# Normalising the attention output on three engines, with a later projection

## What was changed

ScalarE copies the transposed product, 9 columns a head, from PSUM to a new SBUF buffer `o_few`, and this copy is what frees the bank `t1`. VectorE takes the 16 reciprocals a partition from that buffer, some banks later than before. GpSimd forms the product into `o_tok`, under a new semaphore `o_tok_done`: between the two halves of its causal selects, and after both in the step t = 2. The transpose to channels moves from slot 5 to slot 8 of the step t = 1, the projection from slot 8 of that step to slot 0 of t = 2, the copy between them from slot 7 to slot 9, and the addition to `x` from slot 0 to slot 2. In the step t = 2 the transpose to tokens moves from slot 3 to slot 4.

```diff
-        o_rcp = sb("o_rcp", [P, C, HG])
+        o_few, o_rcp = sb("o_few", [P, C, HG, VW]), sb("o_rcp", [P, C, HG])
...
 # TensorE
             def to_channels(half, par):
                 pe.wait_ge(out_taken, 6 * (2 * half + par) + 5)
+                pe.wait_ge(o_tok_done, STEPS * (2 * half + par) + STEPS)
                 transposes(t1, o_tok).then_inc(out_psum, 1)
...
-                behind, out_of = moved(half, par, t, -1), moved(half, par, t, -2)
+                behind, out_of, done = (moved(half, par, t, -n) for n in (1, 2, 3))
...
-                    if k == (3 if t == 2 else 1) and exists(*out_of):
+                    if k == (4 if t == 2 else 1) and exists(*out_of):
                         to_tokens(*out_of)
...
-                    if t == 1 and exists(*out_of):
-                        if k == 5:
-                            to_channels(*out_of[:2])
-                        elif k == 8:
-                            output(*out_of[:2])
+                    if t == 1 and k == 8 and exists(*out_of):
+                        to_channels(*out_of[:2])
+                    if t == 2 and k == 0 and exists(*done):
+                        output(*done[:2])
...
 # ScalarE
+            def take_out(half, par, t):
+                w = 2 * half + par
+                act.wait_ge(out_psum, 6 * w + t + 1)
+                act.wait_ge(o_tok_done, STEPS * w + t)
+                nc.scalar.copy(o_few[:], t1[:, :].rearrange("p (c h v) -> p c h v", c=C, h=HG)[:, :, :, 0:VW]).then_inc(out_taken, 1)
...
+                    if k == (6 if t == 2 else 3) and exists(*out_of):
+                        take_out(*out_of)
...
-                    if k == 7 and t == 1 and exists(*out_of):
+                    if k == 9 and t == 1 and exists(*out_of):
                         take_channels(*out_of[:2])
...
+            take_out(*last_seq, STEPS - 1)
             ffn_head(1, 0, (lambda: None, lambda: take_channels(*last_seq)))
...
 # VectorE
-            def normalised(half, par, t):
-                w = 2 * half + par
-                o = t1[:, :].rearrange("p (c h v) -> p c h v", c=C, h=HG)
-                dve.wait_ge(out_psum, 6 * w + t + 1)
-                nc.vector.reciprocal(o_rcp[:], o[:, :, :, DH]).then_inc(rcp_done, 1)
-                dve.wait_ge(rcp_done, STEPS * w + t + 1)
-                nc.vector.tensor_tensor(o_tok[:, :, HG * DH * t:HG * DH * (t + 1)].rearrange("p c (h d) -> p c h d", h=HG),
-                                        o[:, :, :, 0:DH],
-                                        o_rcp[:].rearrange("p c (h o) -> p c h o", o=1).to_broadcast([P, C, HG, DH]),
-                                        ALU.mult).then_inc(out_taken, 1)
+            def denominators(half, par, t):
+                dve.wait_ge(out_taken, 6 * (2 * half + par) + t + 2)
+                nc.vector.reciprocal(o_rcp[:], o_few[:, :, :, DH]).then_inc(rcp_done, 1)
...
-                    if k == 0 and t == 2 and exists(*done):
+                    if k == 2 and t == 2 and exists(*done):
                         add_output(*done[:2])
...
-                    if k == 1 and exists(*out_of):
-                        normalised(*out_of)
+                    if k == (8 if t == 2 else 5) and exists(*out_of):
+                        denominators(*out_of)
...
 # GpSimd
+            def normalised(half, par, t):
+                pool.wait_ge(rcp_done, STEPS * (2 * half + par) + t + 1)
+                settled(pool)
+                nc.gpsimd.tensor_tensor(o_tok[:, :, HG * DH * t:HG * DH * (t + 1)].rearrange("p c (h d) -> p c h d", h=HG),
+                                        o_few[:, :, :, 0:DH],
+                                        o_rcp[:].rearrange("p c (h o) -> p c h o", o=1).to_broadcast([P, C, HG, DH]),
+                                        ALU.mult).then_inc(o_tok_done, 1)
+
             def select(half, par, t):
+                out_of = moved(half, par, t, -2)
                 for pair in range(2):
+                    if pair and t != 2 and exists(*out_of):
+                        normalised(*out_of)
...
+                if t == 2 and exists(*out_of):
+                    normalised(*out_of)
...
             window(B // 2 - 1, 1, last=True)
+            normalised(B // 2 - 1, 1, STEPS - 2)
+            normalised(B // 2 - 1, 1, STEPS - 1)
```

More of the change, by code:

```diff
@@ L154, in build @@
         pv_psum, pv_taken = sem("pv_psum"), sem("pv_taken")
-        out_psum, out_taken, rcp_done = sem("out_psum"), sem("out_taken"), sem("rcp_done")
+        out_psum, out_taken, rcp_done, o_tok_done = sem("out_psum"), sem("out_taken"), sem("rcp_done"), sem("o_tok_done")
         stored = sem("stored")
@@ L1003, in _ @@
             slot(B // 2, 0, 0)
-            normalised(*last_seq, STEPS - 1)
+            denominators(*last_seq, STEPS - 1)
             ffn_step(1, 0, 0, True, False, (lambda: None, lambda: add_output(*last_seq)))
```

## What the kernel has to compute

```python
def block(x):                                   # x: [8, 512, 128], float32
    x = x + 0.5 * ffn(layernorm(x))             # 8 experts, top 2
    x = x + attention(layernorm(x), Wqkv, Wo)
    x = x + 0.5 * ffn(layernorm(x))
    return x

def attention(x, Wqkv, Wo):                     # H = 16 heads of DH = 8
    q, k, v = split(x @ Wqkv.T)
    q, k = rotary(q), rotary(k)
    scores = einsum("bhqd,bhkd->bhqk", q, k) / sqrt(DH)
    scores = where(causal, scores, -inf)
    attn = softmax(scores, axis=-1)
    return einsum("bhqk,bhkd->bhqd", attn, v).transpose(0, 2, 1, 3).reshape(b, t, d) @ Wo.T
```

## Where the time went without the edit

| what | value |
|---|---|
| time, median of 3 runs | 608.09 us (604.85 to 608.38) |
| profiled execution, its time and its span | 608.06 us, 606.3 us |
| mean granted clock of TensorE | 0.978 |
| TensorE (PE) busy | 564.7 us, 93% |
| VectorE (DVE) busy | 508.4 us, 84% |
| ScalarE (ACT) busy | 366.3 us, 60% |
| GpSimd (POOL) busy | 243.0 us, 40% |
| row maxima on VectorE (L942), four shapes, 512 in all | 237.5 us, mean 518 ns |
| reciprocal on VectorE (L951), from 210 to 450 us | 27 of mean 253 ns |
| copy of the maxima on ScalarE (L697), the same stretch | 27 of mean 246 ns |
| TensorE's weight loads of the projection (L493), idle before them, the same stretch (6 sequences) | 1.4 us, released by ScalarE's copy of the channels (L705) |

### Profiler output for the unedited kernel

One profiled execution on the slowest core, in us unless ns is written; L12 is line 12 of the kernel. 1 busy time (PEld: TensorE's weight loads), 2 busy tenths in 40 slices (PEclk: granted clock), 3 DMA queues, 4 the chain that ended last, 5 costly groups with the idle time before them and its releaser, 6 DMA issues.

```text
span 606.3 us, 15242 instructions
## 1 busy us (share of the span) xinstructions
PE 564.7 (93%) x4144; PEld 356.2 (59%) x4144; DVE 508.4 (84%) x2219; ACT 366.3 (60%) x708; POOL 243.0 (40%) x495
## 2 busy tenths in 40 slices
PE   1999999999966999999999999999988899999997
PEld 1877887788842334434443443444433398888886
DVE  4798889888888999898989989898992278888886
ACT  3555656565522777676767767677666655555552
POOL 2126554665456445444444544444452311111110
PEclk9999999999977899999999999999999999999999
DMA  8941011174381223322331333232000000000001
GB/s 241 208 91 29 25 52 52 44 122 94 91 145 46 62 59 78 81 68 55 81 79 45 76 80 65 55 80 41 2 2 4 1 1 19 18 17 17 17 19 35
DMA packets 26902, 36.33 MB, mean 60 GB/s; under 512 B 6536, under 2 KB 20872, under 8 KB 26632
## 3 DMA queue, kind: packets, MB, share of 16 engines
q1 hardware_dynamic: 24488, 34.70, 24.8%
q10 hardware_dynamic: 2368, 1.12, 0.7%
HBM read 27.01 MB, written 8.39 MB: 58 GB/s over the span
## 4 chain that ended last, share of the span: by engine, by line
PE 64%; DVE 21%; issue 8%; ACT 5%; DVEq 1%; POOL 1%; DMA 1%; ACTq 0%; POOLq 0%
PE bank L347 14%; PE bank L473 9%; PE bank L459 9%; PE bank L439 9%; DVE bank L942 7%; PE bank L333 5%; PE bank L335 4%; PE bank L334 4%; PE bank L312 3%; ACT prob L689 3%; DVE row_max L942 2%; PE bank L483 2%; DVE acc L861 2%; DVE x L861 1%; PE bank L493 1%
## 5 line engine op out<-in xcount | busy, mean ns | idle before, releaser
L942 DVE CUSTOM_DVE_ANT_0 bank<-bank,mask 128x512 f32<-128x512 f32 (+3 forms) x512 | 237.5, 518 | 21.9 <-PE bank L439 20.0
L689 ACT ACTIVATE prob<-bank 128x512 f32<-128x512 f32 x320 | 178.0, 597 | 81.1 <-PE bank L459 76.7
L1093 POOL TENSOR_SCALAR_AFFINE_SELECT prob<-prob 128x256 f32<-128x256 f32 x256 | 99.9, 408 | 143.0 <-ACT prob L689 142.0
L439 PE MATMUL bank<-kst,qst 96*128 96x512 bf16 (+3 forms) x512 | 125.8, 309 | 11.5 <-DVE row_max L942 6.0
L861 DVE SCALAR_TENSOR_TENSOR acc<-bank,weight,acc 128x128 f32<-128x128 f32 x384 | 111.4, 343 | 23.1 <-PE bank L347 20.8
L459 PE MATMUL bank<-qst,kst 128*128 128x512 bf16 (+3 forms) x512 | 124.8, 306 | 5.3 <-ACT prob L689 4.8
L347 PEld LDWEIGHTS bank<-w,hidden 128*128 128x128 f32 x768 | 98.9, 192 | 10.5 <-issue 2.2
L613 ACT ACTIVATE hidden<-bank,b 128x512 f32<-128x512 f32 x96 | 65.9, 691 | 63.9 <-PE bank L335 63.0
L347 PE MATMUL bank<-w,hidden 128*128 128x128 f32 x768 | 103.6, 279 | 0.4 <-DVE acc L861 0.4
L473 PE MATMUL bank<-prob,v_win 128*9 128x512 f32 (+3 forms) x1024 | 93.2, 438 | 0.1
L459 PEld LDWEIGHTS bank<-qst,kst 128*128 128x128 bf16 x512 | 40.7, 98 | 85.0 <-ACT prob L689 58.3
(11 more groups left out here) (101 smaller groups left out, 697.7 us busy)
## 6 DMA issues: line engine op xcount, KB each, us to landing
kst<-qk_parts_dram SPq DMA_DIRECT2D x96, 96.0 KB
qk_parts_dram<-qk_parts SPq DMA_DIRECT2D x48, 128.0 KB, 2.3
qst<-qk_parts_dram SPq DMA_DIRECT2D x64, 64.0 KB
qst<-qk_parts_dram SPq DMA_DIRECT2D x32, 96.0 KB
qst<-qk_parts_dram SPq DMA_DIRECT2D x64, 32.0 KB
out<-x SPq DMA_DIRECT2D x8, 256.0 KB, 2.3
qst<-in_pad SPq DMA_DIRECT2D x2, 896.0 KB
kst<-in_pad SPq DMA_DIRECT2D x2, 896.0 KB
```

Source lines behind the costliest of these rows:

```text
L439: last = nc.tensor.matmul(sm[S_USES[k]][:, col:col + width], qst[par][0:MAX_ROW, h, i * P:(i + 1) * P], kst[par][0:MAX_ROW, h, 0:width], s ...
L689: nc.scalar.activation(prob[t % 2][:, k * T:(k + 1) * T], st[k % 2][:, :], ACT.Exp, scale=SCALE).then_inc(st_taken, 1)
L942: last = nc.vector.tensor_tensor_reduce(out=scores, in0=scores, in1=mask[:, T - width:T], scale=1.0, scalar=NEG, op0=ALU.add, op1=ALU.max, ...
L1093: nc.gpsimd.affine_select(out=out, in_=out, compare_op=ALU.is_ge, fill=0.0, base=0, pattern=pattern, channel_multiplier=-1).then_inc(causa ...
```

## A guess before measuring

TensorE's own queue was taken to set the pace of nearly all of a step. About 0.45 us a sequence, 3.6 us in eight, less 1 us once at the end, gave -2.6 us from 608.09: 605.5 us, range 600.5 to 609.5.

## On the chip

About level: a run takes 0.26% more time than it did.

The changed kernel took 608.74 us (median of 12 runs, 607.93 to 609.66) against 607.48 us (604.85 to 608.38, 12 runs) of the kernel before. The ratio is 1.0026, with a 95% interval of 1.0016 to 1.0037: a small but clear loss, where 605.5 us was predicted.

A forecast was written before the change was run, and what follows sets the result against it.

The forecast's parts named there:

- The gain in a sequence: Attention loop: about 0.45 us gained in each sequence by the later projection and freed VectorE, 3.6 us in eight.
- three terms: Per sequence: 0.16 us left of the 1.81 us, 0.23 us projection's wait, perhaps 0.1 us late transpose in the third step.
- The largest term: Projection's wait for ScalarE's copy of the channels, to be gained: 1.4 us over six sequences, 0.23 us each.
- the tail: After the last sequence: longer path of copy, reciprocal, product and transpose, estimated to cost 1 us once.
- A plain step: Attention step of ten banks, 8.34 us: gains next to nothing, as VectorE's freed time only lengthens its 0.22 us wait.
- The way to the other side: GpSimd's product and the new copy delay TensorE some 0.6 us more a sequence, ending at 613 us; no separate chance.

## Afterwards

### Why the prediction was wrong

The prediction was 605.5 us against 608.09 us, a gain of 2.6 us; measured was a loss of 1.26 us, 608.74 against 607.48 us, inside the range of 600.5 to 609.5 us but on the other side of zero.

**The main cause, which the prediction missed.** It summed the moved projection over eight equal sequences and put the last one at nothing extra. There ScalarE also scales the first tokens of the feed-forward stage (four activations, 1.65 us). Before the change, the copy that the projection needs stood ahead of this work, and TensorE computed the projection before this work held it up. The change put the copy and the projection behind it. TensorE stood idle 2.4 us in two pieces (1.94 us for an exponential and 0.48 us for the copy, in the trace of a kernel with the same instructions there and no missing record), then the granted clock was 0.50 for 3.4 us. The third step of that sequence, where the projection now lies, took 10.61 us instead of 8.62 us, and the first three steps 33.43 us instead of 31.47: +2.0 us, more than the whole net loss. With the scaling put behind the copy and the last two exponentials of the step, and all else of the change kept, TensorE waited 0.51 us ahead of the projection, the low stretch was gone, the third step took 8.77 us, and the kernel took 606.89 us, at a ratio of 1.0000 to the kernel before. With the later transposes and projection alone, and the normalisation left on VectorE, the kernel took 607.96 us, ratio 1.0020, with the same low stretch.

How the 2 us split between the idle time and the clock was not run by itself. An estimate from the traces is half and half. In the complete trace with the low stretch, TensorE's waits here are 1.94 + 0.48 + 0.26 us; with the scaling put behind they are 0.51 + 1.13 us, which is 1.0 us less, and the first three steps are 2.2 us shorter. The projection alone took 0.81 us longer at the lower clock in the changed kernel (1.97 against 1.16 us). The granted clock fell to 0.50 at this place in the three kernels whose TensorE had just waited behind the scaling for an exponential and for the copy (it was busy about 0.8 us of 460 to 462 us in the changed kernel). It stayed at 1.00 in the kernel before and in the two with the copy put first. The Trainium skill, page "TensorE: Matmul & The Clock Gate", Part 1 (The HAM clock gate), says that a gate passes one of two rates, 1.2 or 2.4 GHz, by how busy TensorE has been of late. The traces agree as far as they go: 0.50 after 2.4 us of waiting in the changed kernel, and 1.00 after 1.7 us in the kernel before.

**The gain in a sequence.** The prediction had 0.45 us a sequence, 3.6 us in all (its three terms, 0.16, 0.23 and 0.1 us, add up to 0.49). One sequence of the loop gained 35.17 - 35.09 = 0.08 us, and all seven up to the last one 0.75 us, about 0.1 us each. The largest term, 0.23 us a sequence for the projection's wait on the copy of the channels, was a misreading. The 1.4 us over six sequences are idle time of TensorE's weight loads, which overlap its matmuls; ahead of the projection's matmuls there was none in the kernel before, in its groups of instructions from 210 to 450 us:

```profile
L493 PE MATMUL bank<-w_o,ln_a_xn 128*128 128x128 f32 x48 | 7.0, 288 | 0.0
L493 PEld LDWEIGHTS bank<-w_o,ln_a_xn 128*128 128x128 f32 x48 | 5.8, 191 | 1.4 <-ACT ln_a_xn L705 1.4
```

Nor did the wait shrink: ahead of the weight loads it grew to 3.4 us, as the copy's new place, behind the exponential of slot 9, still lies just ahead of the projection.

**How the two misses share the error.** By the terms of the sum, the last sequence alone, 2.0 us against the forecast gain of 2.6 us, would have left a gain of 0.6 us. The gain that was missing in the loop, about 2.8 us, would alone have made the forecast a loss of 0.2 us. Both together, less the 1 us for the tail that didn't show, give the measured loss.

**The tail.** The prediction took the longer path of copy, reciprocal, product and transpose after the last sequence as 1 us once. It was right in kind and too large: with this last normalisation done by VectorE alone, the transpose came 0.66 us sooner after the copy that starts the path, 0.62 us of it reached the end of the stage, and the kernel took 607.71 us, ratio 1.0010 (1.0000 to 1.0020). Against the kernel before, the changed one showed nothing of it in that stage (115.26 against 115.25 us), as something else in that stage became 0.6 us shorter at the same time, which the prediction didn't have.

**What held.** A plain step gained nothing, as argued: it is 8.35 us after and 8.34 us before, and VectorE's wait for a TensorE bank grew from 0.22 to 0.52 us. VectorE was 9 us less busy for it.

**The way to the other side.** The prediction named a loss of 0.6 us a sequence, from GpSimd's product after the third step, which delays the splitting of the maxima, and from the new copy. It did happen, but at 0.1 us. In the changed kernel the fourth step (t = 3) of the five middle sequences takes 8.44 to 8.50 us, where it takes 8.35 to 8.42 us with the normalisation on VectorE, whether the projection is at its old or its later place; in the sequence after them it is 8.67 against 8.35 us, of which 0.23 us lie later in the step and weren't traced to a cause. All in all the changed kernel takes 0.2 us longer up to the last sequence than the one with the later projection alone. In the middle sequences the chain of waits goes through GpSimd's mask after the splitting, and TensorE's value matmuls start as it ends (start us, length us, what):

```profile
326.65 0.40 POOL prob L1095
...
327.07 1.04 PE bank L473 x8
```

With both edits in the last sequence, the scaling behind the copy and the last normalisation on VectorE, the changed kernel ran at 0.9982 (0.9968 to 0.9996) of the kernel before.

### What to carry to other kernels

When work is moved within a loop body that is also written out for the last round, read the last round by itself, as other work is threaded into it. An operand that the busiest engine needs should be made ahead of work that nobody waits for yet. Freeing an engine that already waits for another only made that wait longer here. Before a wait is priced as a gain, see whether the engine's matmuls were idle too, or only the weight loads that overlap them.

### What the runs showed of the hardware that was not expected

The lower clock came back in the middle of a busy kernel after waits of 1.94 and 0.48 us with one bank of scores between them (2.23 and 0.48 us with the later projection alone). It did not after 1.10 and 0.58 us in the kernel before, nor after 0.51 and 1.13 us with the scaling put behind the copy. Each such stretch lasted 3.4 us in the traces (from 461.8 us in the changed kernel, 461.7 us with the later projection alone, 462.6 us with the last normalisation on VectorE).

An untouched loop became faster. The three rounds of the last feed-forward loop start on VectorE with an accumulation that waits for nothing the profile shows. In the timeline of the kernel before:

```profile
504.08 1.13 DVE L861 SCALAR_TENSOR_TENSOR acc<-bank,weight,x 128x128 f32<-128x128 f32 x4 [0.62 <-issue]
```

And in the changed kernel:

```profile
504.19 1.12 DVE L870 SCALAR_TENSOR_TENSOR acc<-bank,weight,x 128x128 f32<-128x128 f32 x4 [0.26 <-issue]
```

Over the three rounds these waits are 1.4 us before and with the later projection alone, and 0.8 us in all four kernels in which VectorE has no product in the attention loop. These 0.6 us are as much as the longer tail costs, and so would hide it: from the step t = 3 of the last sequence to the last feed-forward sequence, the kernel before and the changed one took 115.25 and 115.26 us, and the changed one with the last normalisation on VectorE took 114.64 us. With that last normalisation on VectorE the tail is as in the kernel before (1.97 us from the copy to the transpose, against 1.98), so its 0.6 us come from elsewhere in the stretch. That they are these waits is argued from the sizes, not shown by a run, and why the waits are shorter stays open.

Six traces with the same instructions up to the first exponential reached it between 194.77 and 196.21 us. One trace of each kernel can't be compared by its span where the effect is 1 us; the stretches from a common point could be.

What stays open is a part of the size: by the same stretches, the kernel with the scaling behind the copy is 1.01 us shorter than the kernel before from the first exponential on, while its runs gave a ratio of 1.0000, whose interval allows a gain of 0.8 us at most. The traces can't settle it, as each is one execution. The kernel before varied most: its 35 runs took 604.49 to 608.27 us, 12 of them at a mean granted clock of 0.978 (median 607.88 us) and 23 at 0.980 to 0.982 (median 606.44 us). Its trace is of an execution of 608.06 us at 0.978. All 12 runs of the changed kernel were at 0.977.

Also open is what the three-engine normalisation is worth by itself. The later projection with the scaling behind the copy, and the normalisation left on VectorE, was not run.
